# Keys at the head of the query pipeline, kept once in fp32, and both block compressions on 64x64 tiles

**Profiler page.** How to read it: one execution, slowest core, us unless ns; L and a number is a source line. 1 busy time by engine, 2 the same in 40 slices (tenths; PEclk the granted TensorE clock), 3 DMA queues, 4 the chain that set the end, 5 groups by cost and what they waited for, 6 DMA issues and landing times. The chain is left out here.

```text
span 2304.7 us, 39560 instructions
## 1 busy us (share of the span) xinstructions
PE 2160.4 (94%) x14689; PEld 1579.8 (69%) x14689; DVE 1768.1 (77%) x2738; ACT 1415.7 (61%) x2471; POOL 1078.0 (47%) x1348
## 2 busy tenths in 40 slices
PE   3899998878999599999999999999999999999988
PEld 3777776666776366666666666666666666666667
DVE  8867765604887688888888888888888888888655
ACT  1234343401333578787787878887878878787643
POOL 0000001404443466666666666666666666666500
PEclk7699998977999799999999999999999999999999
DMA  2100000772444222221221221222222212221255
GB/s 78 37 1 1 1 0 33 195 175 87 174 169 188 84 66 61 66 80 61 66 70 60 76 70 57 75 68 63 70 66 70 69 60 68 66 70 52 79 181 189
DMA packets 117851, 184.63 MB, mean 80 GB/s; under 512 B 30752, under 2 KB 39328, under 8 KB 117152
## 3 DMA queue, kind: packets, MB, share of 16 engines
q1 hardware_dynamic: 108960, 165.37, 23.2%
q10 hardware_dynamic: 8704, 16.78, 1.9%
HBM read 120.16 MB, written 61.93 MB: 79 GB/s over the span
## 5 line engine op out<-in xcount | busy, mean ns | idle before, releaser
L1232 DVE TENSOR_REDUCE nmax<-ps 128x1 f32<-128x1024 f32 x512 | 623.9, 1219 | 59.4 <-PE ps L1127 53.5
L1190 ACT ACTIVATE pt<-ps 128x512 f32<-128x512 f32 x768 | 461.3, 601 | 220.9 <-PE ps L1135 213.2
L1182 ACT ACTIVATE prob<-ps,nmax 128x1024 f32<-128x1024 f32 x512 | 571.4, 1116 | 8.7 <-DVE wl L1235 8.5
L1135 PEld LDWEIGHTS ps<-ident_sb,prob 128*128 128x128 f32 x4096 | 438.9, 141 | 195.0 <-issue 156.0
L1135 PE MATMUL ps<-ident_sb,prob 128*128 128x128 f32 x4096 | 560.7, 280 | 4.5 <-ACT pt L1190 4.5
L1151 PE MATMUL ps<-pt,v_all 128*64 128x256 f32 x4096 | 498.3, 385 | 0.9 <-DVE pt L1256 0.9
L1127 PE MATMUL ps<-k_hi,qa 64*128 64x512 f32 x2048 | 395.8, 422 | 22.5 <-POOL qa L1323 13.2
L1151 PEld LDWEIGHTS ps<-pt,v_all 128*64 128x64 f32 x4096 | 271.8, 136 | 154.3 <-issue 42.5
L1256 DVE COPY pt<-ps 128x512 f32<-128x512 f32 x256 | 177.1, 692 | 160.5 <-PE ps L1135 160.3
L1314 POOL TENSOR_TENSOR prob<-prob,wl 128x192 f32<-128x192 f32 (+1 forms) x512 | 278.5, 577 | 10.0
L1127 PEld LDWEIGHTS ps<-k_hi,qa 64*128 64x128 f32 x2048 | 195.1, 186 | 104.1 <-issue 43.9
(11 more groups left out here) (155 smaller groups left out, 3214.2 us busy)
## 6 DMA issues: line engine op xcount, KB each, us to landing
qf<-q_scr SPq DMA_DIRECT2D x256, 128.0 KB, 2.8
q_scr<-q_ab SPq DMA_DIRECT2D x32, 512.0 KB, 3.0
c_scr<-c_st ACTq DMA_DIRECT2D x32, 512.0 KB, 2.7
c_sb<-c_scr SPq DMA_DIRECT2D x64, 256.0 KB, 2.9
r_sb<-r_scr SPq DMA_DIRECT2D x128, 128.0 KB, 2.9
o_scr<-o_t SPq DMA_DIRECT2D x64, 256.0 KB, 2.0
o<-o_scr SPq DMA_DIRECT2D x64, 256.0 KB, 3.0
kx<-k_scr SPq DMA_DIRECT2D x32, 256.0 KB, 11.8
```

The source lines that it names most:

```text
L1135: ins = pe.transpose(ps[:, 4 + half, (cc % 4) * P:(cc % 4 + 1) * P], prob[:, v % NU, cc * P:(cc + 1) * P], ident[:])
L1182: act.activation(prob[:, u % NU], ps[:, s0:s0 + 2, :].rearrange("p a n -> p (a n)"), ACT.Exp, bias=nmax[:, u % NU:u % NU + 1], accum_out=s ...
L1190: act.activation(pt_view(v, half), t_view(half), ACT.Copy).then_inc(t_free[half], 1)
L1232: dve.tensor_reduce(nmax[:, u % NU:u % NU + 1], src, X, ALU.max, negate=True).then_inc(max_done, 1)
```

**Starting point.**

| what | value |
|---|---|
| median of 3 runs (range) | 2306.65 us (2303.1 to 2307.3) |
| the profiled execution, its own time | 2306.76 us |
| span of its profile | 2304.7 us |
| TensorE busy (PE) | 2160.4 us, 94% |
| VectorE (DVE) / ScalarE (ACT) / GpSimd (POOL) busy | 77% / 61% / 47% |
| mean granted TensorE clock, as a share of full | 0.957 |
| HBM read / written | 120.16 / 61.93 MB |

**Computes.**

```python
q = apply_rope((xn @ W_q).reshape(B, T, H, D), freqs)      # B=2, T=1024, H=32, D=64
k = apply_rope((xn @ W_k).reshape(B, T, HKV, D), freqs)    # HKV=8
v = (xn @ W_v).reshape(B, T, HKV, D)
kb, vb = k / v in 16 blocks of 64 tokens, each flattened to 64*64
kc, vc = kb @ W_ck, vb @ W_cv                               # W_ck, W_cv: 4096 x 64
out_c = softmax(q kc^T / 8) vc                              # compressed attention
out_s = softmax(q k^T / 8) v                                # all tokens
out_w = softmax(q k^T / 8 in a window of 64) v
out = x + ((gated sum of the three) @ W_o) * silu(ffn(xn))
```

**Change tried.** One block, `rope_phase`, takes the place of `kv_phase`, `compress_phase` and `query_phase`. W_k and W_v are loaded during the normalization; W_k is scaled by 1/8 and split there, on ScalarE and GpSimd. One rotation table, W_cv and W_ck are loaded when the last gate/up product of the feed-forward part is done; W_cv and W_ck lie twice, on partitions 0 to 63 and 64 to 127. The keys are eight steps of the same pipeline as the queries (`project`, `turn_pair`, `add`, `store`), stored once, as fp32. Both compressions are fp32 matmuls on two 64x64 tiles of the array, one for each half of the rows. Attention loads fp32 keys and splits them on ScalarE and GpSimd. All large buffers are cut from one arena.

```diff
-    k_scr = dram("k_scr", [2, B, 2, P, 2, T], F32)
+    k_scr = dram("k_scr", [2, B, P, 2, T], F32)
...
             @blk.scalar          # norm_and_weights
+                act.wait_ge(kv_in, 32)
+                act.activation(kv_raw[:, 0], kv_raw[:, 0], ACT.Copy, scale=0.125).then_inc(kv_scaled, 1)
+                act.wait_ge(kv_scaled, 1)
+                for kt in range(KT):
+                    for n in range(2):
+                        act.activation(wk[0][:, kt, n].rearrange("p e (h i) -> p e h i", h=4), k_view(kt, n),
+                                       ACT.Copy).then_inc(wkh_done, 1)
...
+            @blk.gpsimd
+                        pool.tensor_tensor(wk[1][:, kt, n].rearrange("p e (h i) -> p e h i", h=4), k_view(kt, n),
+                                           f32(wk[0][:, kt, n]).rearrange("p e (h i) -> p e h i", h=4),
+                                           ALU.subtract).then_inc(wkl_done, 1)
...
+                @blk.sync        # mlp_phase
+                def _(sp):
+                    sp.wait_ge(gu_ready, NC * NT)
+                    for half in range(2):
+                        cols = slice(half * CH, (half + 1) * CH)
+                        sp.dma_start(rot[:, :, cols], a["rot"][:, :, cols]).then_inc(rot_in[half], 16)
+                    for dst, w_c, landed in ((wcv, "W_cv", wcv_in), (wck, "W_ck", wck_in)):
+                        for r in range(2):
+                            src = a["L0_attn_" + w_c].rearrange("(s d) n -> " + ("s d n" if dst is wcv else "d s n"), s=BS)
+                            sp.dma_start(dst[D * r:D * r + D], src).then_inc(landed, 16)
...
-                for d in range(D):
-                    xs = v_all[:].rearrange("p t (g d) -> p g t d", d=D)[:, :, :, d]
-                    ins = pe.matmul(ps[:, 6, 0:P], wide[:, d, :], xs, start=(d == 0), stop=(d == D - 1))
...
-                pe.wait_ge(x_in, 2 * 16 * B * HKV)
-                for s in range(BS):
-                    xs = kx[:].rearrange("p g (n s) -> p (g n) s", s=BS)[:, :, s]
-                    for n in range(2):
-                        ins = pe.matmul(ps[0:D, 7, 0:NK], wc[:, n, s, :], xs, start=(s == 0 and n == 0),
-                                        stop=(s == BS - 1 and n == 1))
...
+                def compress_v():
+                    pe.wait_ge(wcv_in, 32)
+                    pe.wait_ge(v_done, TB)
+                    for d in range(D):
+                        xs = v_all[:].rearrange("p t (g d) -> p g t d", d=D)[:, :, :, d]
+                        for r in range(2):
+                            rows = slice(D * r, D * r + D)
+                            ins = pe.matmul(ps[rows, 6, 0:P], wcv[rows, d, :], xs[rows], start=(d == 0), stop=(d == D - 1),
+                                            skip_group_check=True)
...
+                def compress_k():
+                    pe.wait_ge(wcp_done, 4)
+                    pe.wait_ge(kx_in, 16 * NG)
+                    for s in range(BS):
...
+                        for b in range(B):
+                            rows = slice(D * b, D * b + D)
+                            xs = kx[rows].rearrange("p g (n s) -> p (g n) s", s=BS)[:, :, s]
+                            w = wcp[rows, s].rearrange("p e i -> p (e i)")
+                            ins = pe.matmul(ps[rows, 7, 0:P], w, xs, start=(s == 0), stop=(s == BS - 1), skip_group_check=True)
...
+                for r in range(NK):
+                    project_k(r)
+                pe.wait_ge(wvl_done, 1)
+                for t in range(TB):
+                    project_v(t)
+                compress_v()
+                compress_k()
                 for s in range(NJ + L_C):
                     if live(s):
-                        project(s)
+                        project_q(s)
...
+                def add(r):      # GpSimd
+                    pool.wait_ge(rotated, r + 1)
+                    if r >= 4:
+                        pool.wait_ge(stored[r % 4], 16 * (r // 4))
...
+                dve.wait_ge(kc_ready, 1)
+                dve.wait_ge(kcb_zero, 1)
+                for e in range(2):
+                    for h in range(REP):
+                        dst, src = kc_part(0, e, h)
+                        dve.tensor_copy(dst, src).then_inc(kcb_ready, 1)
...
+                def key_high(z):     # attention_phase, ScalarE
+                    act.wait_ge(k_in[z % 2], 32 * (z // 2 + 1))
+                    need(act, s_ready, 32 * (z - 1))
+                    act.activation(k_hi[:, z % 2], kf[:, z % 2], ACT.Copy).then_inc(k_high, 1)
...
+                def key_low(z):      # attention_phase, GpSimd
+                    pool.wait_ge(k_high, z + 1)
+                    pool.tensor_tensor(k_lo[:, z % 2], kf[:, z % 2], f32(k_hi[:, z % 2]), ALU.subtract).then_inc(k_low, 1)
```

More of the change, by code:

```diff
@@ L14 @@
 from contextlib import ExitStack
+import math
 import numpy as np
@@ L44 @@
 WW = P + WIN
+ARENA = 32000
 NEG = -1.0e30
@@ L94, in build, with cut @@
     dense = ExitStack()
-    kc_all = sb("kc_all", [P, 2, NBLK * B * HKV], F32, dense)
     xh = sb("xh", [P, KT, NTOK], F32R, dense)
     xl = sb("xl", [P, KT, NTOK], F32R, dense)
-    early_w = ExitStack()
-    kv_raw = sb("kv_raw", [P, 2, KT, HKV * D], F32, early_w)
+    arena_at = nc.sbuf_base
+    sb("arena", [P, ARENA], F32, dense)
+    def cut(name, at, shape, dt=F32):
+        return nc.alloc_sbuf_tensor_at(name, [P] + shape, dt, offset=arena_at + 4 * at)[:]
+    W_DOWN, W_IN, W_K, W_GU, W_SC = 0, 8192, 12288, 14336, 30720
+    kv_raw = v_all[:].rearrange("p t d -> p (t d)")[:, 6 * 1024:].rearrange("p (m k n) -> p m k n", m=2, k=KT)
+    wk = [cut(f"wk{n}", W_K + 1024 * n, [KT, 2, 2, P], F32R) for n in range(2)]
+    rot = cut("rot_sb", W_GU, [3, T])
+    wcv = cut("wcv_sb", W_GU + 3072, [D, D])
+    wck = cut("wck_sb", W_GU + 7168, [BS, D])
+    wv = [cut(f"wv{n}", W_GU + 11264 + 1024 * n, [KT, HKV * D], F32R) for n in range(2)]
     kv_in = sem("kv_in")
+    wkh_done = sem("wkh_done")
+    wkl_done = sem("wkl_done")
+    rot_in = [sem(f"rot_in{n}") for n in range(2)]
+    wcv_in = sem("wcv_in")
     wck_in = sem("wck_in")
-    wck = a["L0_attn_W_ck"].rearrange("(s d) n -> d s n", s=BS)
     x_tok = a["L0_attn_x"].rearrange("b (n p) d -> p (b n) d", p=P)
@@ L181, in _ @@
                     sp.dma_start(packed.rearrange("p (n k) -> p n k", n=n), srcs[m][0]).then_inc(packed_in, 16)
-                for n, w_kv in enumerate(("W_k", "W_v")):
-                    sp.dma_start(kv_raw[:, n], a["L0_attn_" + w_kv].rearrange("(k p) n -> p k n", p=P)).then_inc(kv_in, 16)
+                    if m == 0:
+                        for n, w_kv in enumerate(("W_k", "W_v")):
+                            sp.dma_start(kv_raw[:, n], a["L0_attn_" + w_kv].rearrange("(k p) n -> p k n", p=P)).then_inc(kv_in, 16)
             @blk.vector
@@ L479, in _, with rope_phase @@
                     steps_of(step)(dve)
-    def kv_phase():
+    def rope_phase():
+        NK = 2 * B * 2
+        NJ = HKV * 4
+        NG = B * HKV
         with ExitStack() as c:
[L484 to L498, removed]
+            kx = cut("kx", W_DOWN, [HKV, T])
+            ab = cut("rope_ab", W_IN, [4, 2, CH])
+            wcp = cut("wcp", W_IN, [BS, 2, D // 2])
+            kcb = cut("kcb", W_K, [NG, 2, D])
+            tu = cut("rope_tu", W_GU + 13312, [2, 2, 2, CH])
+            wvh, wvl = wv
+            vcb = cut("vcb", W_GU + 3072, [NG, P])
+            raw = cut("wq_raw", W_GU + 5120, [2, KT, REP * D])
+            wq = [cut(f"wq{n}", W_GU + 11264 + 1024 * n, [2, KT, 2, P], F32R) for n in range(2)]
+            vct = cut("vct", W_GU + 6144, [P])
+            vcn = cut("vcn", W_GU + 6272, [2, D])
+            prob_c = cut("prob_c", W_DOWN, [2, 4, P])
+            pc = cut("pc", W_DOWN + 1024, [2, CH])
+            c_st = cut("c_st", W_DOWN + 2048, [2, 2, CH])
+            ec = cut("ec", W_DOWN + 4096, [16, 16])
+            mc = cut("mc", W_DOWN + 4352, [3, 16])
@@ L499, in kv_phase @@
             wvh_done = sem("wvh_done", c)
             wvl_done = sem("wvl_done", c)
+            proj_ready = sem("proj_ready", c)
+            rotated = sem("rotated", c)
+            summed = sem("rope_summed", c)
+            stored = [sem(f"rope_stored{n}", c) for n in range(4)]
+            kx_in = sem("kx_in", c)
             v_ready = sem("v_ready", c)
             v_done = sem("v_done", c)
-            blk = c.enter_context(nc.Block())
-            raw = kv_raw[:]
-            wvh, wvl = wvh_sb[:], wvl_sb[:]
@@ L507, in k_view @@
[L507 to L518, removed]
-                        for n in range(2):
[L520 to L584, removed]
-                        act.activation(v_all[:, t, :], ps[:, t % 8, :], ACT.Copy).then_inc(v_done, 1)
@@ L680, in _ @@
-            @blk.scalar
-            def _(act):
-                act.wait_ge(wck_in, 16)
-                act.activation(wc_raw[D:P], wc_raw[0:D], ACT.Copy).then_inc(wck_done, 1)
-                act.wait_ge(vc_ready, 1)
```

(183 more changed lines are left out.)

218 lines of the change are left out of this document (57 added, 161 removed).

**After the run.** Run time went down by 1.5%.

The changed kernel takes 2270.94 us, the median of 4 runs (2270.61 to 2276.28), beside 2306.77 us before: the ratio is 0.9853, with a 95% interval of 0.9836 to 0.9871, or 36 us less. 2258 us was forecast, in a range of 2240 to 2282. The profiled execution took 2276.28 us, with a span of 2274.5 us; it is the slowest of the four, and some 4 us of that lie in its attention stage (first score to first output matmul 1447.7 us, before 1444.0 us).

What follows compares the result with a forecast made beforehand. Stages waiting for one another between the feed-forward part and the query steps were taken as the limit; the first query rotation 50 us earlier and 2 us added gave 2306.65 - 50 + 2, about 2258 us, between 2240 and 2282.

Steps and rivals of the forecast that it cites:

- The idle gap: Ahead of the keys' compression: the wait of some 12 us for the reload is gone after the change.
- The clock: Keys' compression: granted clock 0.50 (1.2 GHz) before, full clock after, since the idle gap ahead of it is gone.
- The 64x64 tiles: Both compressions: 256 matmul records each on 64x64 tiles, estimated at 0.09 us a record, so 23 us for each.
- The start: First key rotation: with the split of W_k and the table ready early, near 401 us instead of 405.
- The key steps and the values: Eight key steps and the values: given 46 us, ending near 447, because the values no longer wait for rotations.
- The rest: Query steps keep their TensorE work and pace; attention's split of the keys stays off TensorE's path but for the first load.
- The 2 us that I added: Normalization and attention: GpSimd may hold up VectorE a little during the normalization, so 2 us were added.
- The slow side: Compressions: tiles not overlapping, clock 0.50, 56 us each; key steps held some 5 us; about 2329 us; slower had chance 0.04.

**Why the prediction was right in its direction, with a gain 13 us too large.**

The measured cause. The kernel falls from 2306.77 to 2270.94 us because one block replaces three, and TensorE no longer stops at their borders and for the transfers that stood behind them. Between the end of the feed-forward part and the first query rotation the profiled runs differ by 34.3 us. Of these, 12.5 are the idle time ahead of the keys' compression, where TensorE had waited 11.3 us for the reload. 9.8 are the way from that compression to the first query rotation (13.2 us before, with a wait of 9.2 us for a table loaded behind the border; 3.4 after). 10.7 are the key steps and the values: before, TensorE waited 6.8 us for VectorE in their projections, and behind two of these waits the matmuls came 0.43 us apart at a granted clock near 0.50 instead of 0.23 at 1.00, which is some 3 us more. The new form of the keys' compression, fp32 on two 64x64 tiles, gave 8.4: it lasts 28.0 us where it lasted 36.4, from first to last start. A late start took 7.1 back. Runs bear on the idle time, the late start and the form, as the steps below tell; the 9.8 and the 10.7 are read from the waits before, and no run put them back.

Step by step:

- The idle gap. I said it would go, and it went. Before, the reload's 32 transfers were issued at 457.6 us, behind the border of the block, and TensorE waited 11.3 us for them. Now the first are issued at 428.8 and the last at about 450.9. That order is enough: with the stores doubled and a copy beside each reload the kernel took 2270.58 us, with no wait. That storing the keys once was needed for it is thus not shown; whether half the traffic would have done in the old order was not tried. A gap of 12.35 us put back into the changed kernel held the query steps up by 12.1 us, and the one run took 2286.87 us, 16 more.
- The clock. I said that the keys' compression runs slowly before because an idle gap leaves the clock at 1.2 GHz, and fast after because the gap is gone. This step failed. With the gap of the kernel before filled by 12.5 us of matmuls the time stayed at 0.9997 of before; the clock fell from 1.00 to 0.50 inside the compression, and its records came at the same rate at both levels (0.296 us from start to start at 1.00, 0.287 at 0.50). In the changed kernel with one tile left the pace was 0.218 us a record at 1.00 and at 0.50. The gain of 8 us belongs to the new form of the matmuls, not to the clock. The clock does set the pace of the projections, whose moving columns are neighbours; there the removed waits for VectorE gave back some 3 us of it, which I had not counted.
- The 64x64 tiles. I took 0.09 us a record, 23 us for each compression, from matmuls in attention whose moving columns are neighbours. They took 27.7 and 28.0 us from first to last start, so this term was about 10 us too small in sum. The tiles do overlap: with one of them left out the compressions lasted as long. But each tile needs 0.218 us, because its moving operand takes one element every 256 bytes for the keys and every 2048 for the values; with neighbouring columns, which gives another result, each compression took 14 us, and the kernel 2244.04 us. The Trainium skill (SBUF — State Buffer, under Door 1: The DMA port swizzle) says that SBUF reads at full bandwidth only where consecutive accesses stay in a 16-byte line, and slower where each goes to a new one; this case's traces agree, with 0.109 us a record and tile for neighbours against 0.218 us at 256 and at 2048 bytes. Before, the values' compression ran at nearly the same 0.22 us on one 128x128 tile, which I had not asked the reason of.
- The start. I expected the first rotation at 401 us; it came at 412.3, later than before the change (405.25). I had the table early, but overlooked that the feed-forward block cannot end until the sync queue has issued the loads behind it, and that issuing W_ck takes it 18.98 us. With these two loads issued from ScalarE's queue, the first rotation stood at 401.9 us and the kernel took 2262.61 us.
- The key steps and the values. I gave them 46 us from the first rotation; they took 41, because the projection starts some 5 us ahead of its rotation. That offset a part of the two misses above.
- The rest. Query steps and attention kept their pace, as said (from first score to first output matmul 1444.0 us before, 1447.7 in the slowest run of the changed kernel, which is the profiled one, and 1443.8 with W_ck issued from ScalarE's queue and with the key traffic doubled). The 2 us that I added for the normalization and attention did not show: the feed-forward part ends at 397.0 us in both kernels. With these 2 us too many in the sum, the time came out 13 us above the forecast, though the first query rotation came 16 us late (513.2 for 497). In attention the split of the keys is not on TensorE's path, except for the first load (14.1 us of waiting, 13.2 before).

The slow side did not come: it needed tiles in turn at half the clock, and the tiles overlap while the clock does not set their pace.

**What to carry to other kernels.**

When a merged block removes a gap, look at what still stands at the remaining border: an engine that only issues transfers held up all others here until its last issue was out, so an issue that takes long, 18.23 us for one load in this case, belongs on a queue that nobody waits for at that point. Before a matmul is cut into tiles, ask what paces it: with elements 256 or 2048 bytes apart a record of 128 columns took some 0.22 us, on one 128x128 tile and on 64x64 tiles alike, and on the latter half of that with neighbours. Reading neighbours took a further 23 to 27 us off the changed kernel, against the 8 us of the new form; that run read other elements than the result needs, so what it costs to lay them out that way is not measured. And a low granted clock beside a slow stretch is a cause only if the pace of the records changes when the clock does: in the projections it did (0.43 us for 0.23), in the compressions it did not.

**What the hardware showed beyond that.**

- Two 64x64 tiles on the diagonal of the array overlap: with spread columns one tile alone took the same 28 us as both. With neighbouring columns both took 14.0 us for 256 records, which is 0.055 us a record and 0.109 us for each tile.
- A busy TensorE did not always keep its clock. With one tile left, busy in all of 454 to 505 us, the granted clock fell from 1.00 to 0.50 at about 457 us and stayed there; with two tiles, as busy, it was 1.00 throughout. The old fp32r form of the keys' compression, put right behind 12.5 us of matmuls at 1.00, fell to 0.50 at about 501 us with no pause.
- The same two loads of W_ck took 18.98 us to issue on the sync queue, behind the table and W_cv (0.71 and 18.23 us), and 7.50 us on ScalarE's (0.73 and 6.72). A single one took 0.88 us before the change.
- The old form of the keys' compression came no faster at the higher clock: 256 columns, 256 bytes from element to element, every 0.30 us at 1.00 and every 0.29 us at 0.50, where 512 neighbouring columns of a projection come every 0.23 us at 1.00. What sets the 0.29 us was not tried.
